# Spectrum stage: small operations on the score weights behind the last copies, taps' arithmetic into project, two GpSimd scalings into attention

## The chip, the cores and the metric

The kernel runs on the 8 cores of one Trainium2 chip. Each core works for itself on a quarter of one batch entry (with the other images of that entry where it needs them); nothing synchronizes the cores inside the program. The time is device microseconds of the slowest core. Engines are named PE (TensorE, matrix products), DVE (VectorE), ACT (ScalarE), POOL (GpSimd) and SP (which only issues DMAs).

## The reference

Two metaformer layers on x of shape (2, 32, 128, 128). The first layer's mixer is an attention over Fourier neural operators, its second part a spectral transform unit; the second layer has a resampling convolution and a mixture of experts. The stages that matter here belong to the first mixer:

```python
# layer 0, cut
x = x + _L0_conv_ref(_ln_c(x), ...)
# in _L0_conv_ref:
xa_n = _inorm(xa, norm_g[0], norm_b[0])
k = _fno_layer(xa_n, wK, wKs, bKs, (H // 2, W // 2))
q = _fno_layer(xa_n, wQ, wQs, bQs, (H // 2, W // 2))
v = _fno_layer(xa_n, wV, wVs, bVs, (H, W))
scores = einsum('bhtd,bhsd->bhts', qs, ks) / sqrt(d)
attn_w = softmax(scores)
out = einsum('bhts,bhsd->bhtd', attn_w, vs)
projd = _fno_layer(out, wP, wPs, bPs, (H, W))
# layer 0, second part (later stages):
#   sum over 4 mixers i of weights[i] * _stu(x, sigma, phi, M_u[i], M_phi_plus[i], M_phi_minus[i])
```

Because the spectral filters keep only low modes, the kernel computes the scores from the spectra of the normalized images and from products of the weights of K and Q, without forming k and q.

## The kernel before

The program is a row of stages; each is a block of one instruction list per engine, and a barrier of all engines stands between two stages. The first four stages are spectrum, attention, mix and project.

**Spectrum** (0 to 90 us) holds 32 images, in 8 groups of four (`NS` = 8 slots). For each group DVE normalizes the rows (`norm_rows`, L425, into `xa`) and then the image (`norm_in`, L433, back into `x`, the buffer that the trace calls acts); POOL does the row part of the last 8 images, groups 6 and 7 (L399), and sets `xa_ready`. PE transforms the rows of a group (L515), ACT copies the result to SBUF (L490), PE transforms the columns (L522 to L525, after the copies two groups back, `spec_copied`), and DVE copies the spectrum out of PSUM (L457 to L460, into s_both and the low modes s_xl). After the last copies PE forms Gram products of the spectra (L533), and six DMAs of 64 KB (`move_low`, three from SP and three from ACT) spread the low modes over the partitions for attention. DVE's list has other work between the copies: in `att.weights` the weights of K and Q are combined in parts 0 to 7 (`prepare`, two parts in each of slots 1 to 4; products of 128x256), then `special` (ten small operations that set the zero mode, most on one partition by 32 elements) and `products` (nine, mostly 32x8) in slot 5. In slot 6 stands `mats.taps`, four operations on 128x384 that weigh the matrices `M_u`.

On the side the spectral unit's matrices `M_phi` are joined: they are loaded in eight pieces, ACT weighs each (`weigh`, L1968, one per slot from its slot 1 on and the last one behind the slots), POOL adds them up in two accumulators `mp` and `mm` (L1984, 128x1024), then scales both by the roots of sigma (`scale_sum`, L1998). In attention `join_end` forms their sum and difference (L2005, L2007), and ACT rounds these behind the attention tables (`mats.high`).

SP's list stores each normalized group (`xn_d`), each spectrum (`xf_d`), two tables of filters of 1.12 MB each (`g_d`, behind the spectra of groups 3 and 5), and then issues its three moves; it ends by waiting for all of these.

**Attention** (90 to 121 us): POOL combines the tables of V and P (`tables.run`), DVE multiplies low modes with the weights (L809, L812), PE sums the scores (L863), DVE adds constants (`dct`, L805), and the softmax follows with ACT's exponentials (L850). SP moves the tables that POOL made; ACT rounds them when they have landed (L711), and POOL splits the result.

**Project** (from 186 us): DVE clears a padding buffer (L1274), then waits until the mixed values have been loaded from HBM (L1276).

Which instruction follows which on an engine is fixed by the order of the code; the DMAs of an engine go in its order of issue.

Of the kernel before, what the change touches and what calls it, by code (L numbers as in the profile page):

```python
# [213 lines left out]
def images(t):  # L214
    return bass.ds(STEP * t, STEP)
# [93 lines left out]
def stage_spectrum(k, att, mats):  # L309

    nc, a = k.nc, k.a
    with ExitStack() as ctx:
# [39 lines left out]
        def _(sp):  # L352
# [16 lines left out]
            for s in range(NS + NORMS):  # L369
                if s < NS:  # L370
                    sp.wait_ge(xn_ready, s + 1)
                    sp.dma_start(a["xn_d"][images(s)].rearrange("i h w -> h i w"), x[:, images(s), :]).then_inc(xn_stored[s // 4], 16)
                if s == 4:
                    att.tables.load_small(sp)
                if s == 6:
                    sp.wait_ge(xn_stored[0], 64)
                    sp.wait_ge(rows_done, 4)
                    att.tables.load_values(sp)
                if s >= NORMS:
                    t = s - NORMS  # L380
                    sp.wait_ge(spec_copied, t + 1)
                    sp.dma_start(sub(a["xf_d"], STEP * t * 64 * NM, [[NM, 64], [64 * NM, STEP], [1, NM]]), xfs[:, images(t), :])\
                      .then_inc(stored, 16)
                    if t in (3, 5):
                        filters.store(sp, t // 4)
            move_low(sp, [(att.xl, 0, 0), (att.xl, 0, 1), (att.xw, 1, 0)])
# [7 lines left out]
        def _(p):  # L394
# [6 lines left out]
            mats.join(p, 0)  # L401

        @block.vector
        def _(v):
# [44 lines left out]

            def slot(s, u):  # L450
                if during(s + NORMS, NORMS):
                    if STEP * (s + NORMS) < NI - OWN:
                        norm_rows(s + NORMS)
                    norm_in(s + NORMS)
# [9 lines left out]
                if s == 5:  # L464
                    att.weights.special(v)
                    att.weights.products(v)
                if s == 6:
                    mats.taps(v)

            run_slots(v, slot, NS)  # L470
            v.wait_ge(gram_done, 1)
# [266 lines left out]
def stage_attention(k, att, mats):  # L738

    nc, a = k.nc, k.a  # L740
    with ExitStack() as ctx:
# [54 lines left out]
        def _(p):  # L796
            tables.run(p)
            mats.join_end(p, 0)
# [426 lines left out]
def stage_project(k, att, mats, tables, first):  # L1225

    nc, a = k.nc, k.a
    with ExitStack() as ctx:
# [44 lines left out]
        def _(v):  # L1273
            v.memset(z[64:128, :, :, :, :], 0.0).then_inc(z_padded, 1)  # L1274
            v.wait_ge(att.mixing.z_loaded, 16 * att.mixing.Z_LOADS)
# [559 lines left out]
class StuMatrices:  # L1835
# [173 lines left out]
    def join(self, p, h):  # L2009
# [4 lines left out]
        if h == 0:  # L2014
            p.wait_ge(self.sigma_done, 1)
        for c in range(2):
            self.scale_sum(p, h, c)
# [922 lines left out]
```

## Time and profile before

| | |
|---|---|
| time, median of 3 runs | 755.87 us (755.77 to 757.18) |
| the profiled execution's own time | 757.99 us |
| its span on the slowest core (core 2) | 756.2 us |
| spans of the other cores | 737.8 to 751.5 us |
| share of the span, core 2 | PE 72%, DVE 65%, ACT 49%, POOL 27% |

The trace gives every instruction's start and duration in us from the span's start, on each core; the rows below are of core 2 unless the group says otherwise. A share of busy time is an average over all stages, so it says nothing of the 90 us of the spectrum stage, where DVE is busy nearly throughout.

### The profile page before, as it was taken

What the parts mean: (1) busy time and instruction counts of PE and PEld (TensorE: products, weight loads), DVE (VectorE), ACT (ScalarE), POOL (GpSimd) and SP (SyncE); (2) the same over time, 40 slices, a digit from 0 to 9 for tenths busy, and PEclk for the clock granted to TensorE, in tenths of its full rate; (3) what the DMA queues carried; (4) which work ended last, traced back from release to release, by engine and by line L of the source; (5) the groups of instructions that cost most, each with busy time, mean ns of one, the idle gap of its engine ahead of it and who ended that gap; (6) DMA issues with size and microseconds to landing.
All of it is one profiled execution on the core that took longest, in us unless ns stands there. A gap on an engine that the chain in (4) does not pass through costs nothing. (4 is left out here: it accounts for less than half of the span.)

```text
span 756.2 us, 9390 instructions; the slowest of 8 cores (737.8 to 756.2 us)
## 1 busy us (share of the span) xinstructions
PE 544.7 (72%) x2943; PEld 408.6 (54%) x2943; DVE 493.3 (65%) x1272; ACT 367.1 (49%) x804; POOL 207.3 (27%) x395
## 2 busy tenths in 40 slices
PE   0774454994746768830563999999999964999874
PEld 0552311221515646610433899999998963777662
DVE  5799595995452767786514887878877815322168
ACT  0363105341654768624543787877867721221034
POOL 0394364873374334366300000000000000000006
PEclk9996595999877989975555999999999975899958
DMA  5698276156950000002675535344354161000000
GB/s 152 203 274 260 29 156 130 28 145 134 230 132 4 1 0 2 1 1 76 176 190 141 176 94 159 100 127 131 91 127 122 51 125 43 1 0 1 0 1 28
DMA packets 78324, 72.64 MB, mean 96 GB/s; under 512 B 12049, under 2 KB 73425, under 8 KB 76354
## 3 DMA queue, kind: packets, MB, share of 16 engines
q1 hardware_dynamic: 72498, 65.15, 32.7%
q10 hardware_dynamic: 5200, 4.79, 2.7%
q0 software_dynamic: 576, 2.10, 1.2%
q8 instruction: 24, 0.39, 0.2%
q14 instruction: 26, 0.21, 0.1%
HBM read 56.17 MB, written 14.40 MB: 93 GB/s over the span
## 5 line engine op out<-in xcount | busy, mean ns | idle before, releaser
L2353 DVE TENSOR_TENSOR s_w_low<-s_psw,s_w_high 128x288 fp32r<-128x288 f32 (+1 forms) x256 | 106.3, 447 | 18.6 <-ACT s_w_high L2317 18.4
L2317 ACT ACTIVATE s_w_high<-s_psw 128x288 fp32r<-128x288 f32 (+1 forms) x256 | 100.5, 405 | 27.2 <-PE s_psw L155 25.9
L153 PE MATMUL s_psw<-s_t_high,s_x_high 128*128 128x288 f32 (+1 forms) x256 | 76.1, 297 | 16.2 <-DVE s_x_low L2344 16.1
L2337 DVE TENSOR_TENSOR s_t_low<-s_t_low,s_t_high 128x306 fp32r<-128x306 f32 (+1 forms) x128 | 59.1, 462 | 34.6 <-ACT s_t_high L2301 34.6
L154 PE MATMUL s_psw<-s_t_high,s_x_low 128*128 128x288 f32 (+1 forms) x256 | 75.7, 296 | 0.0
L155 PE MATMUL s_psw<-s_t_low,s_x_high 128*128 128x288 f32 (+1 forms) x256 | 75.6, 295 | 0.0
L2466 POOL MEMSET stu_me_low<- 128x24 f32 x4 | 0.3, 122 | 265.7 <-POOLq L2194 265.7
L2301 ACT ACTIVATE s_t_high<-s_t_low 128x306 fp32r<-128x306 f32 (+1 forms) x128 | 57.3, 448 | 25.8 <-DMA s_t_low<-g_d 15.9
L153 PEld LDWEIGHTS s_psw<-s_t_high,s_x_high 128*128 128x128 f32 x256 | 49.3, 193 | 22.6 <-DVE s_t_low L2337 17.4
L154 PEld LDWEIGHTS s_psw<-s_t_high,s_x_low 128*128 128x128 f32 x256 | 49.2, 192 | 5.3
L155 PEld LDWEIGHTS s_psw<-s_t_low,s_x_high 128*128 128x128 f32 x256 | 49.2, 192 | 0.0
L1496 DVE BATCH_NORM_STATS2 st<-s_f 128x6 f32<-128x128 f32 x96 | 20.4, 277 | 19.8 <-ACT s_f L1662 19.8
L2749 POOL TENSOR_TENSOR s_part_b<-s_kept,s_g 128x512 f32<-128x512 f32 x2 | 3.0, 1512 | 100.7 <-DVE s_g L2677 100.7
L1767 PEld LDWEIGHTS s_psa<-s_rows,s_xg 128*128 128x128 f32 x128 | 18.3, 215 | 22.3 <-ACT s_xg L1686 13.5
L1767 PE MATMUL s_psa<-s_rows,s_xg 128*128 128x128 f32 x128 | 19.9, 307 | 14.0 <-ACT s_xg L1686 9.5
L153 PE MATMUL s_acc<-s_w_high,stu_me_high 128*128 128x512 f32 x72 | 28.5, 396 | 1.8 <-DVE s_w_low L2353 1.8
L154 PE MATMUL s_acc<-s_w_high,stu_me_low 128*128 128x512 f32 x72 | 28.4, 395 | 0.0
L155 PE MATMUL s_acc<-s_w_low,stu_me_high 128*128 128x512 f32 x72 | 28.4, 395 | 0.0
L1034 PE MATMUL s_psz<-s_y,prob_t 128*32 128x512 f32 x160 | 26.0, 652 | 1.4 <-DVE s_y L985 1.1
L153 PE MATMUL s_acc<-s_w_high,stu_mo_high 128*128 128x512 f32 x68 | 26.8, 394 | 0.0
L154 PE MATMUL s_acc<-s_w_high,stu_mo_low 128*128 128x512 f32 x68 | 26.8, 394 | 0.0
L155 PE MATMUL s_acc<-s_w_low,stu_mo_high 128*128 128x512 f32 x68 | 26.8, 393 | 0.0
(454 smaller groups left out, 1511.0 us busy)
## 6 DMA issues: line engine op xcount, KB each, us to landing
s_t_low<-g_d SPq DMA_DIRECT2D x96, 153.0 KB
s_t_low<-g_d SPq DMA_DIRECT2D x32, 136.0 KB
xt_d<-xa ACTq DMA_DIRECT2D x16, 256.0 KB, 4.1
s_mload<-in_M_phi_plus SPq DMA_DIRECT2D x6, 512.0 KB, 9.2
s_mload<-in_M_phi_minus SPq DMA_DIRECT2D x6, 512.0 KB, 8.2
s_x_low<-xt_d SPq DMA_DIRECT2D x3, 1024.0 KB, 7.3
g_d<-big SPq DMA_DIRECT2D x2, 1120.0 KB, 9.1
acts<-in_x SPq DMA_DIRECT2D x4, 512.0 KB, 8.8
```

Source lines behind the costliest of these rows:

```text
L153: matmul(out, lhs[0], rhs[0], start=start, stop=False)
L154: matmul(out, lhs[1], rhs[0], start=False, stop=False)
L155: return matmul(out, lhs[0], rhs[1], start=False, stop=stop)
L1034: mm = pe.matmul(psz[at:at + T, nh, :], w[:, oc, :], product(n, j)[:, 512 * h:512 * h + 512], start=(oc == 0 and j < 2), stop=(oc == OCS - ...
L1496: ins = v.bn_stats(st[:, one, :], x[:, one, :])
L1767: mm = pe.matmul(ps_a[:, t % 2, j, :], xg[:, t % 2, j, :], rows[:, :], start=True, stop=True)
L2301: act.activation(tf[0][:, m % RING, 0:width], raw[:, m % RING, 0:width], ACT.Copy).then_inc(t_high, 1)
L2317: act.activation(spread(w[0], n, q, s), bank(n, q, s), ACT.Copy).then_inc(w_high, 1)
L2337: v.tensor_tensor(tf[1][:, m % RING, 0:width], raw[:, m % RING, 0:width], tf[0][:, m % RING, 0:width].bitcast(F32), ALU.subtract).then_inc ...
L2353: v.tensor_tensor(spread(w[1], n, q, s), bank(n, q, s), spread(w[0], n, q, s).bitcast(F32), ALU.subtract)\
L2466: p.memset(t[..., edge].bitcast(F32), 0.0).then_inc(padded, 1)
L2749: p.tensor_tensor(part_b[:, j, :, :], kept[:, j, 1, :, :], g1[:, j, 4:8].unsqueeze(2).broadcast_to([128, 4, HW]), ALU.mult)\
```

## The change

Four things change in spectrum, and two stages take what leaves it:
- DVE normalizes group 4 already in slot 0, 5 in slot 1, 6 in slot 2 and 7 in slot 3, each one slot earlier.
- `special` and `products` leave slot 5 and stand behind all slots, ahead of the copy of the Gram products; `taps` leaves slot 6 and stands in project, behind the memset of the padding.
- POOL's two scalings leave `join` and stand in attention between `tables.run` and `join_end`; POOL waits for the sigma roots at the end of spectrum.
- SP issues its three moves ahead of the last group's spectrum store instead of behind it.

```diff
                 if s >= NORMS:
                     t = s - NORMS
                     sp.wait_ge(spec_copied, t + 1)
+                    if t == NS - 1:
+                        move_low(sp, [(att.xl, 0, 0), (att.xl, 0, 1), (att.xw, 1, 0)])
                     sp.dma_start(sub(a["xf_d"], STEP * t * 64 * NM, [[NM, 64], [64 * NM, STEP], [1, NM]]), xfs[:, images(t), :])\
                       .then_inc(stored, 16)
                     if t in (3, 5):
                         filters.store(sp, t // 4)
-            move_low(sp, [(att.xl, 0, 0), (att.xl, 0, 1), (att.xw, 1, 0)])
             sp.wait_ge(ident_loaded, 16)
...
             mats.join(p, 0)
+            p.wait_ge(mats.sigma_done, 1)
...
+            AHEAD_OF = ((3, 4), (5,), (6,), (7,), (), (), (), ())
+
             def slot(s, u):
-                if during(s + NORMS, NORMS):
-                    if STEP * (s + NORMS) < NI - OWN:
-                        norm_rows(s + NORMS)
-                    norm_in(s + NORMS)
+                for n in AHEAD_OF[s]:
+                    if STEP * n < NI - OWN:
+                        norm_rows(n)
+                    norm_in(n)
                 v.wait_ge(spec_done, s + 1)
...
-                if s == 5:
-                    att.weights.special(v)
-                    att.weights.products(v)
-                if s == 6:
-                    mats.taps(v)
 
             run_slots(v, slot, NS)
+            att.weights.special(v)
+            att.weights.products(v)
             v.wait_ge(gram_done, 1)
...
             tables.run(p)
+            for c in range(2):
+                mats.scale_sum(p, 0, c)
             mats.join_end(p, 0)
...
             v.memset(z[64:128, :, :, :, :], 0.0).then_inc(z_padded, 1)
+            mats.taps(v)
             v.wait_ge(att.mixing.z_loaded, 16 * att.mixing.Z_LOADS)
...
-        if h == 0:
-            p.wait_ge(self.sigma_done, 1)
-        for c in range(2):
-            self.scale_sum(p, h, c)
```

DVE's list at the end of the spectrum stage, before. L457 begins the copies of a group, L618 is the first operation of `special`, L641 the last of `products`, L2034 and L2036 are the taps, L472 copies the Gram products:

```order
L457 COPY s_both<-s_psx 128x256
L459 COPY s_xl<-s_psx 64x4x16
L460 COPY s_xl<-s_psx 64x4x16
L618 MEMSET s_const 128x32
...
L641 TENSOR_SCALAR s_qk<-s_qk 128x8
L457 COPY s_both<-s_psx 128x256
...
L2034 TENSOR_SCALAR s_mut<-stu_x_first,s_t 128x384
L2036 SCALAR_TENSOR_TENSOR s_mut<-stu_x_first,s_t,s_mut 128x384 x3
L457 COPY s_both<-s_psx 128x256
...
L472 COPY gram<-s_psa 128x32
```

The same place now, with the last of the weights' parts (L608) ahead of it:

```order
L608 TENSOR_SCALAR s_ci<-s_ci,s_sign 128x256
L461 COPY s_both<-s_psx 128x256
...
L461 COPY s_both<-s_psx 128x256
...
L461 COPY s_both<-s_psx 128x256
L463 COPY s_xl<-s_psx 64x4x16
L464 COPY s_xl<-s_psx 64x4x16
L619 MEMSET s_const 128x32
...
L642 TENSOR_SCALAR s_qk<-s_qk 128x8
L473 COPY gram<-s_psa 128x32
```

The copies of groups 5, 6 and 7 now follow one another, the small operations stand between them and the Gram products' copy, and the taps are gone from the stage.

POOL's list at the border of spectrum and attention, before (L1984 adds to an accumulator, L1998 scales one, L280 to L298 are `tables.run`, L2005 and L2007 `join_end`, L718 splits the tables):

```order
L1984 TENSOR_TENSOR s_mm<-s_mm,s_mload 128x1024
L1998 TENSOR_TENSOR s_mp<-s_mp,s_sq 128x1024
L1998 TENSOR_TENSOR s_mm<-s_mm,s_sq 128x1024
L312 UNCONDITIONAL_BRANCH
L795 UNCONDITIONAL_BRANCH
L280 TENSOR_TENSOR acts<-acts,s1b_herm 128x64 x4
...
L298 TENSOR_TENSOR acts<-acts 128x512
L2005 TENSOR_TENSOR s_mload<-s_mp,s_mm 128x1024
L2007 TENSOR_TENSOR s_mm<-s_mp,s_mm 128x1024
L718 TENSOR_TENSOR s_d<-s_d,s_raw 128x1024 x2
```

And now:

```order
L1988 TENSOR_TENSOR s_mm<-s_mm,s_mload 128x1024
L312 UNCONDITIONAL_BRANCH
L796 UNCONDITIONAL_BRANCH
L280 TENSOR_TENSOR acts<-acts,s1b_herm 128x64 x4
...
L298 TENSOR_TENSOR acts<-acts 128x512
L2002 TENSOR_TENSOR s_mp<-s_mp,s_sq 128x1024
L2002 TENSOR_TENSOR s_mm<-s_mm,s_sq 128x1024
L2009 TENSOR_TENSOR s_mload<-s_mp,s_mm 128x1024
L2011 TENSOR_TENSOR s_mm<-s_mp,s_mm 128x1024
L719 TENSOR_TENSOR s_d<-s_d,s_raw 128x1024 x2
```

The two scalings moved from the last sums of spectrum to the place ahead of the two sums of attention.

SP's DMAs at the end of spectrum, now (L384 stores the spectrum of a group, L2103 the second table of filters, L348 are the moves); before, both last stores of L382 stood ahead of the three moves:

```order
L384 DMA xf_d<-s_both 64x4x64 x2
L2103 DMA g_d<-big 128x2240
L384 DMA xf_d<-s_both 64x4x64
L348 DMA s_xl<-s_xl 64x1x256 x2
L348 DMA s_xw<-s_xl 64x1x256
L384 DMA xf_d<-s_both 64x4x64
L312 UNCONDITIONAL_BRANCH
```

The last spectrum store moved behind the moves; the filter table keeps its place, two stores ahead of the end.

## Rows read from the trace of the kernel before

**Rows 1.** Waits, 25 to 91 us: who waited for whom, us, times, longest.

```profile
PE s_psa L533 <- DVE s_xl L460: 12.7, 1, 12.7
```

**Rows 2.** DVE in order of time, spectrum: start, us, line, operation, tiles, [idle before].

```profile
44.61 0.42 DVE L457 COPY s_both<-s_psx 128x256 f32<-128x256 f32 x1 [0.36 <-PE s_psx L525]
...
50.93 3.48 DVE L433 TENSOR_SCALAR acts<-xa,s_scale,norm_b 128x128 f32<-128x128 f32 x4
...
62.35 0.43 DVE L570 TENSOR_TENSOR s_cr<-s_cr,s_pars 128x256 f32<-128x256 f32 x1
62.81 1.11 DVE L433 TENSOR_SCALAR acts<-xa,s_scale,norm_b 128x128 f32<-128x128 f32 x4
...
69.15 0.09 DVE L618 MEMSET s_const<- 128x32 f32 x1
...
70.27 2.23 DVE L615 TENSOR_TENSOR s_ci<-s_ci,s_skip 1x32 f32<-1x32 f32 x1
...
79.65 0.42 DVE L457 COPY s_both<-s_psx 128x256 f32<-128x256 f32 x1
...
80.69 1.93 DVE L2036 SCALAR_TENSOR_TENSOR s_mut<-stu_x_first,s_t,s_mut 128x384 f32<-128x384 f32 x3
...
83.13 0.25 DVE L460 COPY s_xl<-s_psx 64x64 f32<-64x64 f32 x1
...
89.69 0.09 DVE L474 MEMSET s_xt<- 1x32 f32 x1 [1.11 <-DMA s_xw<-s_xl]
```

**Rows 3.** PE and ACT in order of time, 63 to 89 us.

```profile
63.98 3.78 PE L515 MATMUL s_psa<-s_rows,acts 128*128 128x256 f32 x8 [6.15 <-DVE acts L433]
67.69 0.69 PE L522 MATMUL s_psx<-s_yt,s_down 128*64 128x256 f32 x1
68.77 2.19 ACT L1968 ACTIVATE s_mload<-s_mload,s_t 128x1024 f32<-128x1024 f32 x2
69.03 0.63 PE L525 MATMUL s_psx<-s_yt,s_cols 128*64 128x256 f32 x1
...
83.43 4.88 PE L533 MATMUL s_psa<-s_both 64*32 64x32 f32 x128 [12.66 <-DVE s_xl L460]
```

**Rows 4.** Busy time by stretch: length; PE, PEld, DVE, ACT, POOL; clock, DMA share, GB/s.

```profile
84.00:90.00 6.00, 4.31 (x124) 4.18 (x118) 0.28 (x2) 0.00 (x0) 0.00 (x0) 0.50 0.66 79
```

**Rows 5.** POOL in order of time, spectrum and the sums in attention.

```profile
38.04 7.25 POOL L399 TENSOR_SCALAR xa<-acts,s_mean,s_rstd 128x128 f32<-128x128 f32 x8
...
51.18 2.36 POOL L1984 TENSOR_TENSOR s_mm<-s_mm,s_mload 128x1024 f32<-128x1024 f32 x1
...
70.06 2.40 POOL L1984 TENSOR_TENSOR s_mp<-s_mp,s_mload 128x1024 f32<-128x1024 f32 x1 [8.03 <-ACT s_mload L1968]
...
74.98 1.93 POOL L1998 TENSOR_TENSOR s_mp<-s_mp,s_sq 128x1024 f32<-128x1024 f32 x1
...
103.07 2.38 POOL L2005 TENSOR_TENSOR s_mload<-s_mp,s_mm 128x1024 f32<-128x1024 f32 x1
```

**Rows 6.** DVE in order of time, start of project.

```profile
191.05 0.25 DVE L1276 TENSOR_SCALAR big<-big,dc 1x32 f32<-1x32 f32 x1 [4.02 <-DMA big<-z_d]
```

**Rows 7.** The tensor g_d: its DMAs, issue to landing (two of the stores).

```profile
L2103 SPq DMA_DIRECT2D g_d<-big x2: 602/948/1294, 56.2 to 69.9; - x2
...
DMA to landing us min/median/max: 4.5/9.1/13.6
```

**Rows 8.** DMA issues, 54 to 66 us: engine, count, KB each, median us to landing.

```profile
xf_d<-s_both SPq DMA_DIRECT2D x2, 64.0 KB, 8.9
```

**Rows 9.** DMA issues, 66 to 90 us.

```profile
xf_d<-s_both SPq DMA_DIRECT2D x3, 64.0 KB, 2.1
```

**Rows 10.** ACT in order of time, attention, core 2.

```profile
114.27 1.15 ACT L711 ACTIVATE s_d<-s_raw,s_part 128x1024 fp32r<-128x1024 f32 x1 [2.08 <-DMA s_raw<-acts]
```

**Rows 11.** DVE in order of time, attention, core 2.

```profile
109.64 0.12 DVE L805 TENSOR_TENSOR s_dct<-s_dcv 1x32 f32<-1x32 f32 x1
```

**Rows 12.** ACT in order of time, attention, core 0.

```profile
114.36 1.15 ACT L711 ACTIVATE s_d<-s_raw,s_part 128x1024 fp32r<-128x1024 f32 x1 [0.20 <-DMA s_raw<-acts]
```

## The prediction

> **What bounds the kernel now.** I read the spans of the cores first, then the waits of the spectrum stage (0 to 90 us, where most edits are), then the engines' instructions there in order of time, on core 2, the slowest. In the waits the reader is to see that TensorE sits 12.7 us before the Gram products for VectorE's last copy at line 460 [rows 1]. VectorE itself hardly waits: from the copies of group 2 (44.61) to the end of the copies of group 7 (83.13 + 0.25 = 83.4) its rows touch [rows 2]. So the stage's end is VectorE's list of work, then a tail: the moves that leave at 83.4, the last landing just ahead of the memset at 89.69, so 6.3 us, of which I count 6.2 as the moves [rows 2]. TensorE's Gram products run 83.43 to 88.31 at a granted clock of 0.50, the 1.2 GHz level, and are hidden under that tail [rows 3, 4].
>
> The second thing to see is what stretches VectorE. A product on one partition and 32 elements, both inputs in SBUF, takes 2.23 us at 70.27; GpSimd's sum of 128x1024 runs from 70.06 to 72.46 [rows 2, 5]. A normalization of four images takes 1.11 us at 62.81 and 3.48 us at 50.93, where a GpSimd sum starts at 51.18 [rows 2, 5]. So such an operation, begun while GpSimd sums, ends about when the sum does: a block of 2.0 to 2.4 us per sum.
>
> **The change part by part**, in times of core 2.
>
> *Special values and products (slots' tail).* They fill 69.15 to 79.65: 10.5 us [rows 2]. This contains two blocks under the sum at 70.06 and the one right behind it (2.05 us each, if the 2.23 us product alone takes 0.18) and two of about 1.6 us under the two scalings from 74.98 on, 1.93 us long [rows 5]. Without blocks it is 10.5 - 7.3 = 3.2 us. Behind the last copies it lies beside moves and Gram products, which need 6.2 us, and is hidden with 3 us to spare; uncovered it would cost 3.2.
>
> *Taps.* Four operations, the last three of them 1.93 us from 80.69, with the first 2.4 us between the copies of groups 6 and 7 [rows 2]: off the list. In project they stand in a VectorE wait of 4.02 us for the mixed values [rows 6]. I take nothing; without that cover, 2.4.
>
> *Normalizations one slot earlier.* This is not free. Group 6 is normalized out of GpSimd's xa, ready at 38.04 + 7.25 = 45.3 [rows 5]. VectorE reaches it at 41.9 (44.61 less the 0.36 us of waiting in that row and less group 5's two normalizations of 1.15, which are then done [rows 2]) and waits. Group 2's copies move from 44.61 to 46.4. Behind it stand parts 2 and 3: six products at 0.46 us each (62.35 to the next start at 62.81 [rows 2]) and two blocks, to 53.9. Then group 7 is normalized, 1.0 us, by 54.95 instead of 63.9. Copies of group 3 end at 55.6, parts 4 and 5 (eight products, 3.7 us, and two blocks of 2.05) at 63.3, and the copies of group 4 at 63.9, half a microsecond ahead of now. TensorE's row transform of group 7, which today waits 6.15 us for this normalization and starts at 63.98 [rows 3], can start when group 6 is through, near 58. ScalarE's last two weighings then come near 61 instead of 68.77 [rows 3], and GpSimd's last two sums come near 62.1 and 64.5 instead of 70.06 and 72.5: they now block parts 6 and 7. I price that at one partial and one whole block, 0.5 + 2.0 us, between none (both miss) and 3.4 (a load lands late and both hit whole): nine products, 4.05 us, plus 2.5 bring parts 6 and 7 to 70.4.
>
> *The last three copies.* Groups 5 and 6 take 0.6 us each, so copies of 5 are done at 71.0. TensorE may transform group 7 only then (line 519 waits for copies two back); at the half clock one such transform took 67.69 to 69.03 + 0.63, 1.97 us [rows 3]. The copies of 7 end at 71.0 + 1.97 + 0.7 = 73.7, against 83.4: **9.7 us earlier**.
>
> *The tail and SP's queue.* The second store of filters g_d (1.12 MB) follows the store of group 5 on SP, so its issue goes from 69.9 [rows 7] to about 71.7, while the moves come forward by 9.7. Its two issues took 4.5 and 13.6 us to land [rows 7]; the long one was issued where other stores of 64 KB took 8.9 us, the short one where they took 2.1 [rows 8, 9]. By 71 the loads are through, so I take 4.5: landing at 76.2, 2.5 us into the moves. The moves keep the DMA engines at a share of 0.66 over 6.0 us, 4.0 us of work [rows 4], so the overlap costs between nothing and 2.5; I take 1.0. The last store of group 7 now stands behind SP's three moves, and SP ends the stage by waiting for it: I add 0.3. Stage end: 73.7 + 6.2 + 1.0 + 0.3 = 81.2 against 89.7, **-8.5**.
>
> The Trainium skill (DMA: Bandwidth & Descriptors, Queues, rings and completion order) says that one queue's descriptors are taken in order by each DMA engine, while an engine alternates between queues packet by packet. By it ScalarE's three moves do not wait behind the store and SP's three do, which would make the overlap about half of 2.5, 1.2 instead of 1.0; that a store queued behind others on SP takes 8.9 instead of 2.1 us agrees [rows 8, 9].
>
> *GpSimd's scalings in attention.* Two of 1.93 us, 3.8 in all, put ahead of two sums that now start at 103.07, 2.38 us each [rows 5]. The sums end at 111.8 instead of 107.9; what reads them stands on ScalarE behind the roundings that begin at 114.27 [rows 10], so that side is hidden. But the second sum then covers 109.4 to 111.8 (in today's times), and VectorE reaches its small products (dct, both inputs in SBUF, 1x32) at 109.64 [rows 11]: a 2.0 us block that the trace of before doesn't have, in the chain to the softmax's exponentials on ScalarE. VectorE's own end there, 2 us later, lies beside the four roundings of 1.15 us from 114.27 on [rows 10]. Behind the exponentials ScalarE waits for the moved tables: 2.08 us on core 2, but 0.20 on core 0 [rows 10, 12]. So the block costs nothing on core 2 and 1.8 on core 0; the end of the stage follows ScalarE there. Bounds 0 and 1.9; I take 0.5, nearer to core 2, the slowest core.
>
> **Sum:** -8.5 (the stage) + 0.5 (attention) + 0 (project) = -8.0. The profiled execution took 757.99 us (span 756.2), 2.1 above the median of 755.87; I apply the difference to the median: **747.9 us**. After attention nothing is timed by a clock outside the core: stages follow each other by barriers, so the gain should be carried whole.
>
> **The rivals.**
> - *The blocks differ.* If GpSimd's last sums miss parts 6 and 7, 2.5 us more are gained: 745.4. If both hit whole, 748.8. For the first: a late load of the last matrix would push a sum; against: it pushes it into the same nine products.
> - *Attention gives all of it back that it can*, 1.9 instead of 0.5: 749.3. For it speaks core 0's 0.20 us; against, core 2's 2.08.
> - *SP's queue holds the moves.* If the second store lands after 9.1 us (the middle of its two times [rows 7]), at 80.8, SP's moves need about 2.7 more and the stage ends near 83.8: 750.5. For it: the store stands right ahead of the moves. Against: the DMA engines' short backlog at that point.
> - *Slower by the same queue.* If the queue is still as full at 71 us as it was at 56, the store takes 13.6 and the group store ahead of it 6.8 longer (8.9 against 2.1 [rows 8, 9]): the moves end near 71.7 + 20.4 + 3.0 = 95.1, 5.4 us late, 761.8 with attention's 0.5. It decides from a landing of 15 us on. Against it: the second store took 4.5 us when issued only 2 us earlier than I expect it.
> - *The change does not reach the end:* if the copies came earlier but moves and Gram products still ended near 89, say for a wait at the barrier that I don't see, time would stay within a microsecond of 755.9. The 12.7 us that TensorE waits speaks against it.
>
> The Trainium skill has a rule against the edit in attention (SBUF — State Buffer, Who interferes with whom): a VectorE operation with two SBUF inputs and a GpSimd operation that reads SBUF exclude each other, the first to start going to its end. By it dct would wait from 109.64 to the sum's end at 111.8, 2.1 us, which is the rival above; the 2.23 us product agrees [rows 2].
>
> **How the numbers follow.** Forecast 0.60 (its own range 746.2 to 749.6), more gained 0.08, attention's full price 0.10, the queue at 9.1 us 0.12, no change 0.04, slower 0.06. From 0.2% (1.5 us, about what a measurement of this kernel tells from no change) on: faster 0.90, same 0.04, slower 0.06. The range reaches from 745.4 (blocks missed) to 751.0 (queue at 9.1 us with a little of attention's price): it leaves out some 0.16.
>
> **What would show it.** In the profile after: VectorE's copies of group 7 ending near 74 with special values and products behind them, together near 3 us with no row of 2 us; a wait of about 3 us before the normalization of group 6; GpSimd's last two sums near 62 to 67; the next stage's first rows near 81.7; in attention a dct product of about 2 us; taps in project followed by a shorter wait. Wrong I'd be if the store's landing time shows in the wait at the stage's end, or if parts 6 and 7 stretch over 7 us.

## The result and the profile after

The changed kernel takes 750.79 us (median of 8 runs, 747.95 to 752.59), the kernel before 755.82 us beside it: a ratio of 0.9932 (95% interval 0.9912 to 0.9951), 5.1 us faster. The forecast was 747.9, so 8.0 us, with a range of 745.4 to 751.0.

The slowest core changes from execution to execution (core 2 in the profile before, core 3 in the one after), and the time is that of one core. So I compare five points of the program on all eight cores, and besides the time the mean of the eight spans, which scatters less. Times, ratios and mean spans leave out executions in which the cores of a die ran slower at a lower granted clock, and the execution profiled before is a mild case of this (cores 0 to 3: median span 751.4 us at 0.845; cores 4 to 7: 743.1 us at 0.855). Means over the cores of one profiled execution each, us:

| | last copies start (L457, now L461) | attention's first product | roundings start (L711, now L712) | first rows of the stage after attention | project's memset |
|---|---|---|---|---|---|
| before | 82.71 | 90.95 | 113.49 | 121.66 | 184.86 |
| after | 75.52 | 84.73 | 107.93 | 116.09 | 179.22 |
| difference | -7.2 | -6.2 | -5.6 | -5.6 | -5.6 |

So the last copies come 7.2 us earlier, the tail behind them takes 1.0 back, attention 0.6 to 0.7, and from there on the 5.6 us are carried through unchanged. On cores 4 to 7 alone the five differences are -7.2, -6.2, -5.3, -5.3 and -5.3. The mean of the eight spans falls from 746.0 us (73 executions of the kernel before, those that stand beside the experiments below) to 740.6 (8).

VectorE's list in the spectrum stage, core 2 after, in order of time (start, us, line, operation, tiles, [idle before]); it answers to [rows 2]:

```profile
44.48 1.32 DVE L435 TENSOR_SCALAR acts<-xa,s_scale,norm_b 128x128 f32<-128x128 f32 x4 [4.86 <-POOL xa L400]
...
51.27 3.21 DVE L435 TENSOR_SCALAR acts<-xa,s_scale,norm_b 128x128 f32<-128x128 f32 x4
...
56.82 2.46 DVE L571 TENSOR_TENSOR s_cr<-s_cr,s_t 128x256 f32<-128x256 f32 x1
...
61.30 2.33 DVE L571 TENSOR_TENSOR s_ci<-s_w,s_skip 128x256 f32<-128x256 f32 x1
63.66 2.45 DVE L571 TENSOR_TENSOR s_t<-s_w,s_skip 128x256 f32<-128x256 f32 x1
66.14 2.44 DVE L571 TENSOR_TENSOR s_ci<-s_ci,s_t 128x256 f32<-128x256 f32 x1
...
71.31 0.42 DVE L461 COPY s_both<-s_psx 128x256 f32<-128x256 f32 x1
...
74.19 0.42 DVE L461 COPY s_both<-s_psx 128x256 f32<-128x256 f32 x1 [1.57 <-PE s_psx L526]
...
75.75 0.65 DVE L616 TENSOR_TENSOR s_ci<-s_w,s_skip 1x32 f32<-1x32 f32 x1
...
79.41 0.19 DVE L473 COPY gram<-s_psa 128x32 f32<-128x32 f32 x1
81.88 0.09 DVE L475 MEMSET s_xt<- 1x32 f32 x1 [2.29 <-DMA s_xt<-s_xl]
```

The reader is to see three products of parts 6 and 7 (from 61.30 on) that take 2.3 to 2.45 us where 0.43 is usual, and that the last copies then wait only 1.57 us for TensorE. GpSimd beside them, same core, same columns; it answers to [rows 5]:

```profile
60.97 2.36 POOL L1988 TENSOR_TENSOR s_mm<-s_mm,s_mload 128x1024 f32<-128x1024 f32 x1 [1.97 <-ACT s_mload L1972]
63.41 2.41 POOL L1988 TENSOR_TENSOR s_mp<-s_mp,s_mload 128x1024 f32<-128x1024 f32 x1
65.90 2.41 POOL L1988 TENSOR_TENSOR s_mm<-s_mm,s_mload 128x1024 f32<-128x1024 f32 x1
```

The three sums that stood at 59.7, 70.1 and 72.5 before now follow one another, each over one product of parts 6 and 7. This differs by core: on cores 0, 2, 3, 5 and 7 three products of parts 6 and 7 are blocked and the two parts take 10.0 to 10.1 us, on cores 1 and 4 two (8.1 us), on core 6 one (5.6 us); the remaining sums block operations of parts 2 to 5 or normalizations. Six operations ahead of the last copies are blocked on every core. In the tail TensorE forms the Gram products at the clock's lower level, as in [rows 4] (stretch: length; PE, PEld, DVE, ACT, POOL busy (x count); clock, DMA share, GB/s), and the store of the second table lands 4.6 us after its issue at 72.68, inside the moves:

```profile
75.00:82.00 7.00, 4.20 (x128) 4.07 (x128) 4.18 (x20) 0.00 (x0) 0.00 (x0) 0.50 0.82 159
```

```profile
72.68 0.60 SPq L2103 DMA_DIRECT2D g_d<-big  x1
...
74.93 1.49 SPq L348 DMA_DIRECT2D s_xl<-s_xl  x2
```

The DMA engines' share is 0.82 where it was 0.66. In attention the blocked operation stands where the prediction put it, and ScalarE's roundings follow the exponentials without a wait [rows 10, 11]:

```profile
102.08 2.18 DVE L808 TENSOR_TENSOR s_dct<-s_dcv 1x32 f32<-1x32 f32 x1
```

```profile
106.60 1.13 ACT L712 ACTIVATE s_d<-s_raw,s_part 128x1024 fp32r<-128x1024 f32 x1
```

In project the taps lie in the wait that was 4.02 us [rows 6]:

```profile
178.72 0.42 DVE L2034 TENSOR_SCALAR s_mut<-stu_x_first,s_t 128x384 f32<-128x384 f32 x1
179.18 1.93 DVE L2036 SCALAR_TENSOR_TENSOR s_mut<-stu_x_first,s_t,s_mut 128x384 f32<-128x384 f32 x3
182.65 0.25 DVE L1280 TENSOR_SCALAR big<-big,dc 1x32 f32<-1x32 f32 x1 [1.55 <-DMA big<-z_d]
```

### The profile page after: what moved, and what is told of

Same layout as the page of the kernel before. It is cut to its first block and busy times, and to the rows that moved or that the text cites. A ratio compares the mean times of both kernels' runs of the same rounds, so it can differ in the third digit from the quotient of the medians.

```text
span 748.8 us, 9392 instructions; the slowest of 8 cores (734.4 to 748.8 us)
## 1 busy us (share of the span) xinstructions
PE 546.4 (73%) x2943; PEld 409.4 (55%) x2943; DVE 494.3 (66%) x1272; ACT 367.6 (49%) x804; POOL 206.9 (28%) x395
## 2 busy tenths in 40 slices
DMA packets 78324, 72.64 MB, mean 97 GB/s; under 512 B 12049, under 2 KB 73425, under 8 KB 76354
```

## The experiments

Every run stands against runs of the kernel before on the same chip. All of them in one table: time (median, us), 95% interval of the ratio to before, mean of the eight spans, and the means over the cores of three points.

| kernel | time | ratio | mean span | last copies | attention's first product | stage after attention |
|---|---|---|---|---|---|---|
| before | 755.2 to 755.8 | 1 | 746.0 | 82.71 | 90.95 | 121.66 |
| after | 750.79 | 0.9912 to 0.9951 | 740.6 | 75.52 | 84.73 | 116.09 |
| norms back | 748.33 | 0.9887 to 0.9948 | 739.3 | 70.56 | 82.72 | 114.08 |
| sums late | 747.26 | 0.9857 to 0.9936 | 738.2 | 71.18 | 82.08 | 113.53 |
| dct late | 749.87 | 0.9900 to 0.9960 | 739.8 | 75.66 | 84.89 | 115.48 |
| store early | 749.83 | 0.9887 to 0.9947 | 740.0 | 75.33 | 83.91 | 115.30 |
| two sums in attention | 747.37 | 0.9863 to 0.9917 | 739.0 | 70.78 | 79.50 | 113.69 |
| moves after Gram | 749.83 (one run) | | 740.5 | 70.50 | 83.89 | 115.33 |
| taps back | 750.64 | 0.9911 to 0.9958 | 741.7 | 75.91 | 84.52 | 115.97 |
| small operations alone | 753.34 | 0.9950 to 0.9997 | 743.0 | 78.09 | 87.95 | 118.53 |
| one sum each | 748.98 | 0.9874 to 0.9941 | 738.6 | 70.60 | 80.00 | 112.31 |
| few Gram products | 747.96 (one run) | | 738.6 | 70.29 | 80.33 | 111.69 |
| scalings back | 752.07 | 0.9927 to 0.9978 | 742.7 | 78.17 | 87.40 | 118.05 |
| four edits | 744.71 | 0.9813 to 0.9874 | 736.1 | 71.15 | 80.57 | 111.48 |

Intervals of kernels overlap where they differ by 2 us, so between experiments I read the points and the mean spans, and the time only where it is far off. The points are those of one execution each. How far they scatter is seen where kernels share what lies ahead of a point: the copies of group 5 start at 72.31 to 72.78 us in the changed kernel and runs 3, 4 and 7, and at 68.29 to 68.73 in the kernel before and runs 1, 5, 6, 8, 9 and 10.

**1. The earlier normalizations undone.**

```diff
-            AHEAD_OF = ((3, 4), (5,), (6,), (7,), (), (), (), ())
+            AHEAD_OF = ((3,), (4,), (5,), (6,), (7,), (), (), ())
```

> The changed kernel with the normalizations where they were before (group s+3 in slot s); all its other edits stay. Theory (blocks): the gain at the copies shrank because the earlier normalizations bring GpSimd's last three sums onto the nine products of parts 6 and 7. With the normalizations back the sums fall near 70 and 72.5 us, as before, and parts 6 and 7 run free: the copies of group 7 start near 70 to 71 us instead of 74.0 to 77.1, the small operations then hold the two blocks (3.2 + 4.1 us), and the stage ends 2 to 4 us earlier than in the changed kernel: 747 to 749 us. Rival (TensorE): the earlier normalizations are what lets TensorE transform group 7 in time; with them back it waits for group 7's rows until 64 us and works at half clock, and the copies of 7 come where they now do or later: 750.8 to 752 us.

The copies of group 5 start at 68.49 us on average, where the kernel before has them (68.48) and the changed kernel has 72.64; the last copies come at 70.6, 5.0 earlier than in the changed kernel. TensorE is no hindrance: the wait ahead of the last copies is 0.29 us on core 2. So the earlier normalizations cost the list 4.2 us up to the copies of group 5, where I had counted 70.4 - 68.5 = 1.9. But only 2.0 of the 5.0 us reach attention: the tail takes 12.2 us instead of 9.2. Its rows on core 2 show more than the two blocks that I expected (GpSimd, then VectorE, then TensorE):

```profile
70.25 6.90 POOL L1988 TENSOR_TENSOR s_mp<-s_mp,s_mload 128x1024 f32<-128x1024 f32 x1 [8.02 <-ACT s_mload L1972]
77.23 2.38 POOL L1988 TENSOR_TENSOR s_mm<-s_mm,s_mload 128x1024 f32<-128x1024 f32 x1
...
71.71 5.49 DVE L616 TENSOR_TENSOR s_const<-s_w,s_skip 1x32 f32<-1x32 f32 x1
...
71.70 4.91 PE L534 MATMUL s_psa<-s_both 64*32 64x32 f32 x128 [0.83 <-DVE s_xl L464]
```

GpSimd's sum takes 6.90 us where 2.4 is usual, and a product of 32 elements waits 5.5 us behind it. Of the four parts of the change this one is a loss as it stands: without it the stage after attention begins 2.0 us earlier, and the mean span is 1.3 us shorter.

**2. GpSimd's last two sums behind the copies of group 6**, the earlier normalizations kept.

```diff
-            mats.join(p, 0)
+            mats.join(p, 0, 0, 6)
+            p.wait_ge(spec_copied, NS - 1)
+            mats.join(p, 0, 6, 8)
```

> The changed kernel, but GpSimd waits for the copies of group 6 before its last two sums; everything else as changed. Theory (blocks): the two sums no longer meet parts 6 and 7, which take about 6 us (one block) instead of 10; the copies of group 7 start 3.5 to 4 us earlier (70.0 to 73.0 us over the cores), and the two blocks fall on the small operations behind them, 3.2 + 4.1 us beside a tail of 7: the stage ends 2 to 3.5 us earlier, 747.3 to 748.8 us. Rival: parts 6 and 7 are stretched by something else (DMA traffic, code loading): they stay at 8 us or more, and the blocked small operations lengthen the tail: 750.8 to 753 us.

The last copies come 4.3 us earlier than in the changed kernel, attention's first product 2.6, as the blocks theory says. On core 2 parts 6 and 7 take 5.6 us instead of 10.0, with one product blocked and not three:

```profile
62.34 1.95 DVE L573 TENSOR_TENSOR s_ci<-s_w,s_skip 128x256 f32<-128x256 f32 x1
64.32 0.42 DVE L573 TENSOR_TENSOR s_t<-s_w,s_skip 128x256 f32<-128x256 f32 x1
```

Runs 1 and 2 take away the same thing in two ways, and both give it back in the tail in part.

**3. dct behind the softmax's subtraction.**

```diff
-            v.wait_ge(loaded, 64)
-            tt(dct[:, :], dcv[:, 1, :], dcv[:, 2, :], ALU.add)
...
             v.tensor_tensor(sc[:, :, :], sc[:, :, :], rows(mx[:, :], T), ALU.subtract).then_inc(shifted, 1)
+            v.wait_ge(loaded, 64)
+            tt(dct[:, :], dcv[:, 1, :], dcv[:, 2, :], ALU.add)
...
```

> The changed kernel, but DVE's four small operations on dct and dc in attention stand behind the subtraction that the exponentials wait for. Theory (block, then a landing): the 2.05 us come back on the way to the exponentials on every core (20.8 us from the first product to the exponentials instead of 22.9), but ScalarE's roundings then wait for the tables' landing again, so the stage gains 0 to 1.8 us by core, 0.7 on average: 749.5 to 750.8 us. Rival: the landing has moved too and all comes back: 748.7 us. Other rival: something else now holds the exponentials (the score sums on TensorE), and nothing comes back.

From attention's first product to the exponentials it takes 21.14 us instead of 22.88, and to the roundings 22.41 instead of 23.20: 0.8 us back, as the theory says, and on core 2 the roundings wait 1.46 us for the landing of the moved tables again:

```profile
107.44 1.15 ACT L712 ACTIVATE s_d<-s_raw,s_part 128x1024 fp32r<-128x1024 f32 x1 [1.46 <-DMA s_raw<-acts]
```

**4. The second table of filters stored behind group 4.**

```diff
-                    if t in (3, 5):
-                        filters.store(sp, t // 4)
+                    if t in (3, 4):
+                        filters.store(sp, t - 3)
```

> The changed kernel, but the second table of filters is stored behind the spectrum of group 4 instead of group 5, about 10 us before the moves. Theory (overlap): the moves share the DMA engines with that store's 1.12 MB, which is why the way from the copies of 7 to attention's first product takes 9.2 to 9.5 us instead of 8.3; with the store gone from there the way shortens by 0.7 to 1.0 us, 749.8 to 750.1 us. Rival: the tail is longer for SP's own order (the last spectrum store behind three moves, waited for at the stage's end): nothing is gained, 750.8 us. Other rival: the store now competes with the last loads of M_phi, GpSimd's last sum comes later, and parts 6 and 7 lengthen: 751 to 753 us.

The way from the last copies to attention's first product is 8.58 us instead of 9.21 (before: 8.24). So about 0.6 of the 1.0 us that the tail lost is the overlap of the store with the moves (the tail takes 9.23 us in runs 3 and 11, which keep the store where it was). The last matrix was not late for it: copies of group 5 at 72.45 us, 72.64 in the changed kernel.

**5. Four edits, with the last two sums in attention** (normalizations back, dct late, store early, and this):

```diff
-            mats.join(p, 0)
+            mats.join(p, 0, 0, 6)
...
             tables.run(p)
+            mats.join(p, 0, 6, 8)
```

> The changed kernel with four edits together: normalizations where they were before; GpSimd's last two sums out of spectrum, into attention between the tables and the scalings; dct and dc behind the subtraction; the second table of filters stored behind group 4. Theory: the copies of 7 start near 70.5 us as with the normalizations back (70.6 on average), no GpSimd work is left under the tail, so that it takes 8 to 8.6 us and not 12; attention's first product comes near 79 us (84.7 in the changed kernel), and attention pays at most one block before the exponentials, its roundings 23.2 to 24.0 us behind the first product: 745 to 746.5 us, faster than both kernels. Rival: the two sums meet the softmax's operations and delay the split of the tables, and attention gives back 2 us or more: 747.5 us or above.

The spectrum stage does what was expected: attention's first product at 79.50 us. But the rival holds for attention: from the roundings to the next stage it takes 11.7 us instead of 8.2. The time, 747.37 us, lies between the two. GpSimd is busy without a gap from the tables to the split on core 1, and the softmax's operations with two inputs wait for it one by one:

```profile
99.78 2.33 DVE L809 TENSOR_TENSOR s_dct<-s_dcv 1x32 f32<-1x32 f32 x1
...
105.29 1.86 DVE L809 TENSOR_TENSOR s_sx<-s_sx,s_rs 128x256 f32<-128x256 f32 x1
...
107.55 2.08 DVE L809 TENSOR_TENSOR s_sc<-s_sx,s_vp 128x256 f32<-128x256 f32 x1
```

**6. Moves behind the Gram products**, on the kernel of run 1.

```diff
+                        sp.wait_ge(gram_done, 1)
                         move_low(sp, [(att.xl, 0, 0), (att.xl, 0, 1), (att.xw, 1, 0)])
...
             s.wait_ge(spec_copied, NS)
+            s.wait_ge(gram_done, 1)
```

> The kernel with the normalizations back, in which the six moves also wait for the Gram products, which lengthens the tail by about 5 us; only the durations in the tail are of interest. In that kernel GpSimd's first sum under the tail took 5.7 to 6.9 us where 2.4 is usual, and the change's small operations on one partition took up to 2.6 us with GpSimd idle; moves, Gram products and the store of the filter table all ran beside them. If the moves do it, both sums take 2.3 to 2.6 us here and the small operations are blocked by the sums alone (2 to 4.5 us in all). If the Gram products do it, the first sum takes 5 us or more again. If the store of the filter table (issued near 70 us, landing near 75) does it, the first is long and the second not, with the Gram products still running.

Without the moves beside it GpSimd's long sum is as long as before, on every core (5.3 to 7.4 us). Core 2:

```profile
69.81 6.48 POOL L1990 TENSOR_TENSOR s_mp<-s_mp,s_mload 128x1024 f32<-128x1024 f32 x1 [6.56 <-ACT s_mload L1974]
76.36 2.39 POOL L1990 TENSOR_TENSOR s_mm<-s_mm,s_mload 128x1024 f32<-128x1024 f32 x1
...
71.17 4.67 PE L536 MATMUL s_psa<-s_both 64*32 64x32 f32 x128 [0.81 <-DVE s_xl L465]
```

The moves are out; the Gram products and the store of the table are left, and run 10 parts them.

**7. Taps back in slot 6.**

```diff
+                if s == 6:
+                    mats.taps(v)
...
-            mats.taps(v)
             v.wait_ge(att.mixing.z_loaded, 16 * att.mixing.Z_LOADS)
```

> The changed kernel with the four taps operations back in slot 6, between the copies of groups 6 and 7. Theory: VectorE waits 1.57 us there for TensorE in the changed kernel, so the taps' 2.4 us cost only 0.8 to 0.9: copies of 7 start near 76.4 us on average (75.5 changed), attention's first product 0.8 later, 751.5 us; project keeps its wait for the mixed values, shorter by nothing or longer by 2.4. Rival (my step as priced): 2.4 us in full, 753.2 us.

From the copies of group 6 to those of 7 it takes 2.99 us instead of 2.27: 0.7 us, as VectorE's wait there says, and not 2.4. But attention's first product does not come 0.8 us later, as I expected: it starts at 84.52 against 84.73, since the tail takes 8.61 us instead of 9.21. The store of the second table has 0.7 us more there before the moves start, which with run 4 would explain it; it was not tried by itself. The time is that of the changed kernel; the mean span is 1.1 us longer. So moving the taps alone is worth about a microsecond at most once the sums are gone from that place.

**8. The small operations alone**, on the kernel before.

```diff
-                if s == 5:
-                    att.weights.special(v)
-                    att.weights.products(v)
...
             run_slots(v, slot, NS)
+            att.weights.special(v)
+            att.weights.products(v)
```

> The kernel before with one edit: the small operations (special and products) behind the last copies; normalizations, taps, scalings and SP's order stay as before. Theory: the copies of group 5 stay at 68.5 us and the last copies come near 73 to 76 us (taps ahead of them, under two sums), so most of the change's gain at the copies is this one edit; but the small operations now lie under the scalings and the moves and take 6 to 9 us, and attention's first product comes at 83 to 86 us (84.7 in the changed kernel): 749 to 751.5 us, as fast as the whole change. Rival (the parts add up as I priced them): without the taps' 2.4 us and with the blocks of two sums and two scalings behind the copies, the gain is less than half of the change's: 753 us or more.

My theory fell: the last copies come at 78.09 us instead of 73 to 76, attention's first product at 87.95 instead of 83 to 86. The rival is nearer: 753.34 us. By the points the gain is rather more than half of the change's: the stage after attention begins 3.1 us earlier than before, where the whole change gives 5.6. The taps, which now meet the sums and scalings that the small operations met before, take their blocks over; core 1:

```profile
69.08 7.37 DVE L2035 SCALAR_TENSOR_TENSOR s_mut<-stu_x_first,s_t,s_mut 128x384 f32<-128x384 f32 x3
```

Before, these three took 1.93 us [rows 2]. A block does not belong to the operation that shows it; it belongs to GpSimd's work, and goes to whichever such operation VectorE reaches then.

**9. One of the two sums in each stage**, the Gram products held until the first is done (normalizations back, dct late, store early).

```diff
             pe.wait_ge(spec_copied, NS)
+            pe.wait_ge(mats.added[0], 3)
...
-            mats.join(p, 0)
+            mats.join(p, 0, 0, 7)
...
             tables.run(p)
+            mats.join(p, 0, 7, 8)
```

> The changed kernel with the normalizations back, the second table stored behind group 4, dct and dc behind the subtraction, GpSimd's seventh sum under the tail with the Gram products held until it is done, and the eighth sum in attention behind the tables. Theory: the Gram products hold up whatever GpSimd and VectorE read out of SBUF beside them, so the sum takes 2.4 us when they come behind it; it ends near 72.6 us on average, Gram products end near 77.6, and the tail stays at 8 to 8.8 us: attention's first product near 79.3 us. One sum more in attention leaves the softmax's last operations one block, which its end does not show: roundings 22.4 us behind the first product, the next stage 8.2 to 9.0 us behind these (11.7 with both sums there): 744.5 to 746.5 us. Rival: the small operations, pushed behind the sum and into the Gram products, end the tail, and one sum in attention costs half of what two cost: 747 us or more.

The sum takes 2.34 to 2.35 us again on every core, as expected. The rest is nearer to the rival: the tail takes 9.4 us where I expected 8 to 8.8, and from the roundings to the next stage it is 10.3 us. That stage begins 3.8 us earlier than in the changed kernel, but the time of 748.98 with its interval does not tell it from the changed kernel; the mean span is 2.1 us shorter. Where the rest of the 3.8 goes in the later stages I didn't find.

**10. One Gram product in eight**, on the kernel of run 1.

```diff
-            for r in range(DS):
-                at = T * (r % 4)
-                mm = pe.matmul(ps_s[at:at + T, 0:NI], xds[:, :, r], xds[:, :, r], start=(r < 4), stop=(r >= DS - 4))
+            for r in range(0, DS, DS // 8):
+                at = T * (r // 8 % 4)
+                mm = pe.matmul(ps_s[at:at + T, 0:NI], xds[:, :, r], xds[:, :, r], start=(r < DS // 2), stop=(r >= DS // 2))
```

> The kernel with the normalizations back, in which only one Gram product in eight is formed (the kernel leaves out the other seven eighths); moves and the store of the filter table stay where they are. If the Gram products hold GpSimd up, its first sum under the tail falls from 5.7 to 6.9 us to about 3 us (2.4 and an eighth of the 4.5 us extra), and the second starts near 73 us. If the moves or the store do it, it stays at 5 us or more.

The first sum takes 2.37 to 2.39 us on all eight cores, with moves and store where they were in run 1. Core 2:

```profile
70.06 2.38 POOL L1988 TENSOR_TENSOR s_mp<-s_mp,s_mload 128x1024 f32<-128x1024 f32 x1 [8.03 <-ACT s_mload L1972]
72.52 2.38 POOL L1988 TENSOR_TENSOR s_mm<-s_mm,s_mload 128x1024 f32<-128x1024 f32 x1
...
71.31 0.48 PE L534 MATMUL s_psa<-s_both 64*32 64x32 f32 x16 [0.83 <-DVE s_xl L464]
```

So it is the Gram products that hold GpSimd up. The price does not follow their number, though: the 0.48 us of them that lie inside the sum cost nothing that can be seen, where I had expected an eighth of the 4.5 us.

**11. Scalings back in spectrum.**

```diff
             p.wait_ge(mats.sigma_done, 1)
+            for c in range(2):
+                mats.scale_sum(p, 0, c)
...
             tables.run(p)
-            for c in range(2):
-                mats.scale_sum(p, 0, c)
```

> The changed kernel with GpSimd's two scalings back in spectrum, right behind its last sum, and out of attention. Theory: the sums end near 70 us there and parts 6 and 7 near 72.6, so the scalings (1.9 us each) block one or two more of their products: copies of 7 start 2 to 4 us later (77.5 to 79.5 on average), or, where the scalings run past the last copies, the Gram products stretch the second; attention gets its 2.05 us to the exponentials and 0.7 us to the roundings back: net 1.3 to 3.3 us slower than the changed kernel, 752 to 754 us. Rival: the scalings fall into the wait ahead of the last copies and cost nothing, and the 0.7 us in attention is all that is seen: 750.1 us.

The last copies come 2.6 us later than in the changed kernel, attention takes 0.7 less to its roundings, and the stage after it begins 2.0 later: moving the scalings is worth 2 us, in the changed order of things.

**12. Four edits on the changed kernel**: sums late, store early, dct late, each of which shortened its own stretch above, and products in slot 2, in the wait for GpSimd's rows, which was not tried by itself (the edit on dct is that of run 3).

```diff
+                if s == 2:
+                    att.weights.products(v)
                 for n in AHEAD_OF[s]:
...
             att.weights.special(v)
-            att.weights.products(v)
...
-            mats.join(p, 0)
+            mats.join(p, 0, 0, 6)
+            p.wait_ge(spec_copied, NS - 1)
+            mats.join(p, 0, 6, 8)
...
-                        filters.store(sp, t // 4)
+                        filters.store(sp, t - 3)
```

> Four edits on the changed kernel that each measured or should measure as a gain: GpSimd's last two sums wait for the copies of group 6; the second table of filters is stored behind group 4; dct and dc stand behind the subtraction; products (nine small operations, 1.3 us) stand in slot 2, where VectorE waits 4 to 5 us for GpSimd's rows. Theory: the gains add, since they lie in different places: from the kernel with the late sums (attention's first product at 82.1 us on average, next stage's first rows at 113.5) 0.6 to 0.8 us for the store, 0.5 to 1.2 for products, since VectorE's list ends that tail, and 0.7 for dct: first product near 80.5, next stage near 111.3, 744.5 to 746.5 us. Rival: GpSimd's two sums, held up by the Gram products, end the tail (GpSimd must finish before the next stage begins), and store and products bring nothing: first product near 82, 747 us.

744.71 us, a ratio of 0.9843 (0.9813 to 0.9874), 10.7 us faster than the kernel before beside it, and the mean span is 4.5 us shorter than the changed kernel's: the gains add, and this version beats both. Attention's first product comes at 80.57 us on average and the next stage at 111.48, as the theory says. The nine products take 1.6 us inside a wait that is 2.32 instead of 4.86; core 2:

```profile
42.10 0.29 DVE L641 TENSOR_TENSOR s_qk<-s_skip 32x8 f32<-32x8 f32 x1
...
46.01 1.08 DVE L437 TENSOR_SCALAR acts<-xa,s_scale,norm_b 128x128 f32<-128x128 f32 x3 [2.32 <-POOL xa L400]
```

## Why the prediction was right, and where its size was wrong

The mechanism was right but for the price of one term and for what the Gram products do to the small operations in the tail, and the forecast went 2.9 us too far. At the last copies 7.2 us were gained on average where 9.7 stood; 2.3 of the missing 2.5 come from that term. That the time lies in the range is in part luck: 750.79 lies outside the forecast's own 746.2 to 749.6, and the upper end of 751.0 stood for a queue that held the moves, which did not come. One of the two signs of being wrong that the prediction named did come, parts 6 and 7 over 7 us: they took 10.0 us on core 2 and 9.0 on average.

- **Normalizations one slot earlier (1.9 us at the copies of group 5): mis-sized; 4.2 measured** (72.64 against 68.48 on average, and 68.49 with them undone in run 1). The step that failed is the price of parts 6 and 7, "one partial and one whole block, 0.5 + 2.0 us": three sums came there back to back, and each blocked one product whole, 10.0 us on core 2 where I had 6.55. The sum at 59.7 us I had counted to parts 4 and 5; it came at 60.97, behind them. My upper bound of 3.4 us was too low even for two sums, which at my own 2.05 us each make 4.1. On core 2 parts 2 to 5 and the normalization between them made most of it good, with three blocked operations where I counted four, so that its copies of group 5 come at 71.31 where I had 70.4. The rows bear out something simpler than my overlaps: each of the six sums blocks one operation, on every core. On the other cores less was made good: the copies of group 2 start 2.3 us later on average (45.36 to 47.67), against 1.3 on core 2, whose rows I took for all, and the copies of group 4 come 0.8 us earlier on average, against 3.2 on core 2; on cores 1 and 4 the normalization behind the wait took 4.4 us by itself, up to the end of a sum.
- **Special values and products behind the copies (hidden, 3.2 us): hidden on most cores, the size off.** They take 4.5 us on core 2 and 6.0 on average up to the Gram copy, since Gram products stretch those of them that lie on partition 64: on cores 0, 3, 4, 5 and 6 one of them takes 2.0 to 2.7 us, and I had said that no such row would be there. On cores 6 and 7 the memset follows without a wait: there they end the tail.
- **Taps in project (0): right.** Project's wait for the mixed values shrank on core 2 from 4.02 to 1.55 us, and the mean way from project's memset to its first use stayed (4.98 to 4.90 us).
- **Last copies: right.** Copies of 5, 6, a wait of 1.57 us at the lower clock, copies of 7.
- **Tail (+1.2 us): right in size.** 1.0 measured, 0.6 of it by the store (run 4). What of the remaining 0.4 is the last spectrum store behind the moves, and what the small operations that end the tail on cores 6 and 7, was not tried.
- **Attention (+0.5, bounds 0 to 1.9): right.** 0.66 on average, from -0.4 on core 7 to 1.7 and 1.8 on cores 0, 4 and 6; the block of 2.05 us is on the way to the exponentials on every core, and the landing of the tables hides the rest (run 3).
- **The gain is carried whole: right.** 5.6 us at the stage after attention, 5.6 at project, 5.4 in the mean of the spans.

Of the rivals, the one that both sums hit whole (748.8 us) came nearest in its mechanism. The nearest number, 750.5 us, is that of the queue at 9.1 us, and it did not come, nor did the slower one: the second store landed after 4.6 to 4.9 us on every core. The rule of the Trainium skill (SBUF — State Buffer, Who interferes with whom) that an operation on VectorE with two SBUF inputs waits for a GpSimd operation to its end agrees with attention (2.18 us) and with parts 6 and 7 here (2.33 to 2.45 us).

## What to carry to other kernels

Count GpSimd's operations, not overlaps: here each GpSimd pass over SBUF cost VectorE one block as long as VectorE had products with two SBUF inputs, normalizations or other tensor-scalar operations on SBUF to do (a 1x32 one waits 2.2 us in run 1), and a reordering only chooses who pays; it gains when the pass falls where VectorE waits, and moving the work that shows the block (run 8) does not remove it. When an edit brings one engine's list forward, ask what else is released by it, on every core, since waits differ by core by more than the terms that are summed. Four edits in different places, added to the change, doubled its gain (10.7 us against 5.1, run 12).

## What the hardware showed that I had not expected

TensorE's Gram products (128 records of 64x32, all reading partitions 64 to 127 of s_both) hold GpSimd up: its 128x1024 sum takes 5.7 to 6.9 us beside them in run 1, 5.3 to 7.4 without the moves (run 6), 2.38 with an eighth of the products (run 10) and 2.35 when they are held back (run 9). In run 8 it is the second scaling, 1.9 us elsewhere, that takes 5.7 to 7.1 us beside them, on six cores. On core 2 of run 1 the sum nearly stops: it ends 0.54 us behind the last Gram product, with only 1.45 us of its work done ahead of the first. In run 2 the last sum, which starts while the Gram products run, takes 3.5 us on core 2. VectorE's products with inputs on partition 64 are stretched with GpSimd idle, to 2.8 us at most, and those on partitions 0 to 31 are not, neither early nor late beside the Gram products; core 1 of run 5:

```profile
71.12 0.18 DVE L616 TENSOR_TENSOR s_const<-s_w,s_skip 1x32 f32<-1x32 f32 x1
...
71.90 2.54 DVE L616 TENSOR_TENSOR s_ci<-s_w,s_skip 1x32 f32<-1x32 f32 x1
...
75.84 0.15 DVE L638 TENSOR_TENSOR s_qk<-s_skip 32x8 f32<-32x8 f32 x1
...
71.11 5.06 PE L534 MATMUL s_psa<-s_both 64*32 64x32 f32 x128 [0.81 <-DVE s_xl L464]
```

The Trainium skill (SBUF — State Buffer, Who interferes with whom) says that only the port pair that VectorE and GpSimd share causes contention among the engines. Here the measurement differs, and it decides: these products of TensorE hold up reads or writes of GpSimd and VectorE. Which property of them does it (the partitions, the stride between the elements that they read, the many weight loads) was not tried, nor why an eighth of them costs nothing.
